# Batch-norm statistics in two parts, a relu in halves, and a last addition shared between engines, in a graph network with LSTMs on one core

## The edit

- Statistics of the first batch norm: the `bn_stats` of groups 0 to 5 are aggregated before the last groups are there, and put back as two pseudo-entries (`st_f[:, :, 0]`, with their count, mean and count times variance). Group 6 is read from SBUF as before, group 7 straight from PSUM; ScalarE copies group 7 to `z1` afterwards. The final aggregation takes five entries of six numbers in place of sixteen.
- TensorE: the transposes of the small vectors and of W2 stand between the last aggregation and the product of group 6; those of four LSTM matrices stand before the row sums of `adj`; the row sums wait for the statistics. VectorE copies W2 inside the affine step.
- Relu of group 0's first half of features: in two halves of 512 columns, with a wait for each. The loop over the first groups on TensorE and the relu loop on ScalarE have their first turns written out.
- The last rows: of four pieces, the second is added by TensorE (identity times `x_row`, plus the transposed results, in one PSUM bank) and copied out by ScalarE; VectorE adds the first one earlier and the other two at the end.
- ScalarE behind the second batch norm: other order, and one wait more.

```diff
+        st_f = at("st_f", [P, HH, 5, 6], F32, AT_R + 15 * KIB + 768)
+        HALF_COUNT = (NG - 2) * GC / 2
...
-        AT_END = [piece for _, piece in pieces]
+        AT_END = sorted(piece for _, piece in pieces)
...
+        WHOLE_ROWS = AT_END[1:2]
...
# TensorE
-            for g in range(EARLY, NG - 1):
+            for g in range(EARLY, NG - 2):
                 aggregate_1(g + 1)
                 first_product(g)
-            first_product(NG - 1)
+            aggregate_1(NG - 1)
+            pe.wait_ge(agg_tail, NG - 1 - EARLY)
             pe.wait_ge(ld_vec, 16 * 10)
-            pe.wait_ge(z1_sb, 2 * NG)
-            pe.transpose(ps[:, 5, 0:ROWS], raw_v[:, :], ident[0:ROWS, 0:ROWS]).then_inc(vec_ps, 1)
+            pe.transpose(ps[:, 1, 0:ROWS], raw_v[:, :], ident[0:ROWS, 0:ROWS]).then_inc(vec_ps, 1)
...
+            first_product(NG - 2)
+            pe.wait_ge(agg_tail, NG - EARLY)
+            for hh in range(HH):
+                pe.wait_ge(z1_sb, 2 * (NG - 2) + hh + 1)
+                for c in range(2):
+                    weights_1(NG - 1, hh, c).then_inc(last_ps, 1)
...
+            transpose_lstm((0, 2, 3))
+            pe.wait_ge(vec_read, 1)
+            pe.wait_ge(w2_sb, 1)
+            transpose_lstm((1,))
+            pe.wait_ge(z1_sb, 2 * NG)
+            pe.wait_ge(last_read, 2 * HH)
...
+            pe.wait_ge(z2_sb, 1)
+            for hh in range(HH):
+                for c in range(2):
+                    pe.wait_ge(hid_ready, c + 1 if hh == 0 else HH + 1)
+                    last = pe.matmul(ps[:, 4 + c, :], w2_t[:, hh, :], z1[:, hh, 0, c * BANK:(c + 1) * BANK],
+                                     start=hh == 0, stop=hh == HH - 1, skip_group_check=True)
...
+            def whole_rows_out(c, t, half):
+
+                bank = ROW_BANK[c, t, half]
+                bank_free(bank)
+                rows = slice(c * CB + half * GB, c * CB + (half + 1) * GB)
+                pe.matmul(ps[:, bank, :].rearrange("p (b d) -> p b d", b=GB), ident[:, :], x_row[:, rows, t, :],
+                          start=True, stop=False, skip_group_check=True)
+                pe.wait_ge(odd_ready, c + 1)
+                pe.wait_ge(h_done, UNIT[c, LAST] + 1 + (half if (c, LAST) == final_unit else 0))
+                for b in range(GB):
+                    last = pe.matmul(ps[:, bank, b * D:(b + 1) * D], sum_odd[c % 3][:, :, half * GB + b], ident[:, :],
+                                     start=False, stop=b == GB - 1, skip_group_check=True)
+                last.then_inc(out_ps, 1)
...
# ScalarE
-            hidden(NG - 1)
+            for hh in range(HH):
+                act.wait_ge(last_read, 2 * hh + 2)
+                act.activation(z1[:, hh, NG - 1, :], both(4 + 2 * hh), ACT.Copy).then_inc(z1_sb, 1)
...
+            for c in range(2):
+                hidden_relu(0, 0, slice(c * BANK, (c + 1) * BANK))
+            hidden_relu(0, 1, slice(0, GC))
...
+                def whole_rows_in(c, t, half):
+                    act.wait_ge(out_ps, PIECE[c, t, half] + 1)
+                    rows = x_row[:, c * CB + half * GB:c * CB + (half + 1) * GB, t, :]
+                    act.activation(rows, ps[:, ROW_BANK[c, t, half], :].rearrange("p (b d) -> p b d", b=GB),
+                                   ACT.Copy).then_inc(whole_rows, 1)
...
             first_rows(0, 0)
+            first_rows(0, 1)
             seed_1(0, 0)
-            first_rows(0, 1)
-            batchnormed(1, 1)
             first_aggregated_head(0, 0)
             first_rows(1, 0)
             first_aggregated_head(0, 1)
+            batchnormed(1, 1)
             first_rows(1, 1)
...
# VectorE
-            hidden_stats(NG - 1)
             dve.wait_ge(step, links["value"])
-            batchnorm_affine(1, [st1[:, hh, :, :] for hh in range(HH)], 0, HH, (R_B1, R_G1, R_BE1), bn1_ready)
+            for hh in range(HH):
+                last = dve.bn_aggr(mv[:, hh, :], st1[:, hh, 0:2 * (NG - 2), :])
+            link(last)
+            dve.wait_ge(const_ready, 5)
+            dve.tensor_copy(st_f[:, :, 0, 1:5:3], mv[:, 0:HH, 0:1].broadcast_to((P, HH, 2)))
+            link(dve.tensor_scalar(st_f[:, :, 0, 2:6:3], mv[:, 0:HH, 1:2].broadcast_to((P, HH, 2)), HALF_COUNT, None, ALU.mult))
+            dve.wait_ge(vec_ps, 1)
             dve.wait_ge(w2_ps, 1)
+            dve.tensor_copy(vec[:, :], ps[:, 1, 0:ROWS]).then_inc(vec_read, 1)
+            dve.wait_ge(vec_read, 1)
+            aggregate_tail(NG - 1)
+            for hh in range(HH):
+                dve.wait_ge(z1_sb, 2 * (NG - 2) + hh + 1)
+                for c in range(2):
+                    dve.bn_stats(st_f[:, hh, 1 + c, :], z1[:, hh, NG - 2, c * BANK:(c + 1) * BANK])
+            for hh in range(HH):
+                for c in range(2):
+                    dve.wait_ge(last_ps, 2 * hh + c + 1)
+                    dve.bn_stats(st_f[:, hh, 3 + c, :], ps[:, 4 + 2 * hh + c, :]).then_inc(last_read, 1)
+            dve.wait_ge(last_read, 2 * HH)
+            batchnorm_affine(1, [st_f[:, hh, :, :] for hh in range(HH)], 0, HH, (R_B1, R_G1, R_BE1), bn1_ready)
...
                 in_product(1)
+                add_result(*AT_END[0])
                 new_cell(1, kept_product(1))
                 half_product(0)
-                rows = list(AT_END)
-                if rows[0][0] != c:
-                    add_result(*rows.pop(0))
                 half_product(1)
-                for piece in rows:
+                for piece in AT_END[2:]:
                     add_result(*piece)
```

More of the change, by code:

```diff
@@ L187, in gnn_lstm_kernel @@
         z1_ps, z1_sb = sem("z1_ps"), sem("z1_sb")
+        last_ps, last_read, vec_read = sem("last_ps"), sem("last_read"), sem("vec_read")
         bn1_ready, bn2_ready = sem("bn1_ready"), sem("bn2_ready")
@@ L200, in gnn_lstm_kernel @@
         even_ready, odd_ready = sem("even_ready"), sem("odd_ready")
-        out_ps, row_ready = sem("out_ps"), sem("row_ready")
+        out_ps, row_ready, whole_rows = sem("out_ps"), sem("row_ready"), sem("whole_rows")
         out_done = sem("out_done")
@@ L284, in gnn_lstm_kernel @@
                 PIECE[tuple(which)] = len(PIECE)
+        WHOLE_ROWS = AT_END[1:2]
+        ROWS_READY = {}
+        for piece in PIECE:
+            ROWS_READY[piece] = sum((other in WHOLE_ROWS) == (piece in WHOLE_ROWS) for other in ROWS_READY) + 1
         def gates_of(n):
@@ L367, in _ @@
                 rows = slice(c * CB + half * GB, c * CB + (half + 1) * GB)
-                sp.wait_ge(row_ready, PIECE[c, t, half] + 1)
+                sp.wait_ge(whole_rows if (c, t, half) in WHOLE_ROWS else row_ready, ROWS_READY[c, t, half])
                 sp.dma_start(out[rows, :, :].rearrange("b (p t) d -> p t b d", t=TT)[:, t, :, :],
@@ L381, in _ @@
             pool.memset(powers[:, :], -0.5).then_inc(const_ready, 1)
+            pool.memset(st_f[:, :, 0, 0:4:3], HALF_COUNT).then_inc(const_ready, 1)
             pool.wait_ge(const_ready, 4)
@@ L584, in _, with transpose_lstm @@
             early_product(EARLY - 1)
-            for g in range(EARLY, NG - 1):
+            for g in range(EARLY, NG - 2):
                 aggregate_1(g + 1)
                 first_product(g)
-            first_product(NG - 1)
+            aggregate_1(NG - 1)
+            pe.wait_ge(agg_tail, NG - 1 - EARLY)
             pe.wait_ge(ld_vec, 16 * 10)
-            pe.wait_ge(z1_sb, 2 * NG)
-            pe.transpose(ps[:, 5, 0:ROWS], raw_v[:, :], ident[0:ROWS, 0:ROWS]).then_inc(vec_ps, 1)
+            pe.transpose(ps[:, 1, 0:ROWS], raw_v[:, :], ident[0:ROWS, 0:ROWS]).then_inc(vec_ps, 1)
             pe.wait_ge(ld_w, 48)
             for k in range(HH):
-                last = pe.transpose(ps[:, 6, k * P:(k + 1) * P], raw_2[:, k * P:(k + 1) * P], ident[:, :])
+                last = pe.transpose(ps[:, 1, P + k * P:P + (k + 1) * P], raw_2[:, k * P:(k + 1) * P], ident[:, :])
             last.then_inc(w2_ps, 1)
[L599 to L604, removed]
+            first_product(NG - 2)
[4 more added lines that the diff above has]
+                    weights_1(NG - 1, hh, c).then_inc(last_ps, 1)
+            def transpose_lstm(matrices):
+                for n in matrices:
                     for q in range(GATES):
@@ L609, in _ @@
             pe.wait_ge(ld_lstm, 16 * NMAT)
-            transpose_lstm(0, 4)
+            transpose_lstm((0, 2, 3))
+            pe.wait_ge(vec_read, 1)
             pe.wait_ge(w2_sb, 1)
-            pe.wait_ge(rs_read, 1)
+            transpose_lstm((1,))
+            pe.wait_ge(z1_sb, 2 * NG)
+            pe.wait_ge(last_read, 2 * HH)
+            for m in range(TT):
+                last = pe.matmul(ps[:, 7, 0:N], ones[:, :], adj_t[:, m, :], start=m == 0, stop=m == TT - 1)
+            last.then_inc(rs_ps, 1)
             def second_product(i, k):
@@ L618, in second_product @@
                 for hh in range(HH):
-                    pe.wait_ge(hid_ready, HH * (2 * i + k) + hh + 1)
+                    pe.wait_ge(hid_ready, HH * (2 * i + k) + hh + 2)
```

(60 more changed lines are left out.)

## What the kernel has to compute

```python
def block_1(h, adj):
    A = adj + eye; deg = A.sum(0) + A.sum(1) - diag(A)
    A_hat = A * rsqrt(deg)[:, None] * rsqrt(deg)[None, :]
    agg = einsum('nm,bmd->bnd', A_hat, h).reshape(-1, 128)
    z1 = agg @ W1.T + b1                          # 256 features
    hidden = relu(batchnorm(z1, g1, be1))
    return batchnorm(hidden @ W2.T + b2, g2, be2)

def block_2(h, adj):
    h = relu(einsum('ts,bsh->bth', adj, h @ Wg0 + bg0))
    h = relu(einsum('ts,bsh->bth', adj, h @ Wg1 + bg1))
    for p in (1, 2, 3, 4):                        # windows of p nodes
        last = lstm_last(windows(h, p))           # 4 gates, p steps
        h[:, p-1::p] = last
    return h

x = x + block_1(relu(layernorm(x)), adj)
x = x + block_2(relu(layernorm(x)), adj)
```

## The kernel as it stood

| | |
|---|---|
| median of 3 runs | 452.14 us (451.36 to 454.48) |
| profiled execution, its own time | 451.18 us |
| its span | 449.3 us |
| TensorE busy | 425.3 us (95%) |
| VectorE busy | 348.5 us (78%) |
| ScalarE busy | 316.5 us (70%) |
| GpSimd busy | 88.7 us (20%) |
| DMA, mean over the span | 25 GB/s |
| mean granted TensorE clock | 0.992 |

### Its profile

One profiled execution on the slowest core, in us unless ns is written; L12 is line 12 of the kernel. 1 busy time (PEld: TensorE's weight loads), 2 busy tenths in 40 slices (PEclk: granted clock), 3 DMA queues, 4 the chain that ended last, 5 costly groups with the idle time before them and its releaser, 6 DMA issues.

```text
span 449.3 us, 6458 instructions
## 1 busy us (share of the span) xinstructions
PE 425.3 (95%) x2257; PEld 359.0 (80%) x2257; DVE 348.5 (78%) x756; ACT 316.5 (70%) x533; POOL 88.7 (20%) x186
## 2 busy tenths in 40 slices
PE   4999987997999999999999999999999999999994
PEld 3767873446899989986788888899999898888783
DVE  5997986888687765469999787768778877867575
ACT  3876857917899887699988686667676747464453
POOL 3999300005678850000000000000000000000000
PEclk9999999996999999999999999999999999999999
DMA  8900000000000000000000000000000010111103
GB/s 266 318 16 1 1 0 1 0 1 0 0 2 1 3 0 1 1 0 0 2 0 1 1 0 1 0 2 0 2 0 25 23 48 1 48 45 30 44 23 95
DMA packets 17301, 11.30 MB, mean 25 GB/s; under 512 B 587, under 2 KB 17142, under 8 KB 17270
## 3 DMA queue, kind: packets, MB, share of 16 engines
q1 hardware_dynamic: 17270, 10.90, 8.4%
HBM read 6.71 MB, written 4.19 MB: 24 GB/s over the span
## 4 chain that ended last, share of the span: by engine, by line
PE 78%; DVE 8%; ACT 7%; POOL 4%; issue 1%; DMA 1%; DVEq 0%; ACTq 0%; POOLq 0%
PE ps L487 22%; PE ps L488 21%; PE ps L489 21%; PE ps L621 5%; PE ps L707 3%; POOL normed L426 2%; PE ps L644 1%; PE ps L511 1%; POOL lnt L454 1%; PE ps L839 1%; DVE h_lo L1599 1%; DVE gate L1692 1%; DVE gate L1579 1%; DVE lnst L1287 1%; DVE st L1343 1%
## 5 line engine op out<-in xcount | busy, mean ns | idle before, releaser
L1065 ACT ACTIVATE gate<-ps,lbias 128x512 f32<-128x512 f32 (+2 forms) x248 | 144.8, 657 | 69.5 <-PE ps L489 68.0
L487 PE MATMUL ps<-h_hi,wl_hi 128*128 128x512 f32 (+3 forms) x256 | 94.5, 369 | 1.3 <-DVE h_lo L1599 1.3
L488 PE MATMUL ps<-h_lo,wl_hi 128*128 128x512 f32 (+3 forms) x256 | 93.9, 367 | 0.0
L489 PE MATMUL ps<-h_hi,wl_lo 128*128 128x512 f32 (+3 forms) x256 | 93.7, 366 | 0.0
L487 PEld LDWEIGHTS ps<-h_hi,wl_hi 128*128 128x128 f32 x256 | 48.4, 189 | 9.7 <-DVE h_lo L1599 2.0
L1694 DVE TENSOR_TENSOR gate<-gate 128x512 f32<-128x512 f32 (+2 forms) x35 | 21.4, 610 | 42.5 <-ACT gate L1065 42.5
L489 PEld LDWEIGHTS ps<-h_hi,wl_lo 128*128 128x128 f32 x256 | 48.4, 189 | 6.9
L488 PEld LDWEIGHTS ps<-h_lo,wl_hi 128*128 128x128 f32 x256 | 48.4, 189 | 6.1
L487 PE MATMUL ps<-mid_hi,wl_hi 128*128 128x512 f32 (+3 forms) x148 | 53.2, 359 | 0.0
L489 PE MATMUL ps<-mid_hi,wl_lo 128*128 128x512 f32 (+3 forms) x148 | 52.2, 353 | 0.0
L488 PE MATMUL ps<-mid_lo,wl_hi 128*128 128x512 f32 (+3 forms) x148 | 52.2, 352 | 0.0
(11 more groups left out here) (196 smaller groups left out, 909.9 us busy)
## 6 DMA issues: line engine op xcount, KB each, us to landing
out_dram<-x_row SPq DMA_DIRECT2D x16, 256.0 KB, 2.3
x_row<-in_x_dram SPq DMA_DIRECT2D x3, 1024.0 KB, 10.5
raw_l<-in_L_gnn_Wih_dram SPq DMA_DIRECT2D x4, 256.0 KB, 6.3
raw_l<-in_L_gnn_Whh_dram SPq DMA_DIRECT2D x3, 256.0 KB, 5.2
x_row<-in_x_dram SPq DMA_DIRECT2D x2, 256.0 KB, 3.3
x_row<-in_x_dram SPq DMA_DIRECT2D x1, 512.0 KB, 5.0
raw_a<-in_adj_dram SPq DMA_DIRECT2D x1, 256.0 KB, 2.8
raw<-in_L_gnn_W_dram SPq DMA_DIRECT2D x2, 128.0 KB, 7.0
```

Source lines behind the costliest of these rows:

```text
L487: pe.matmul(dst, w_hi, m_hi, start=start, stop=False, skip_group_check=True)
L488: pe.matmul(dst, w_hi, m_lo, start=False, stop=False, skip_group_check=True)
L489: return pe.matmul(dst, w_lo, m_hi, start=False, stop=stop, skip_group_check=True)
L1065: act.activation(gate[:, u % SLOTS, f, 0:cols], ps[:, bank_of(u, f), 0:cols], ACT.Tanh if f == 2 else ACT.Sigmoid, bias=lbias[:, col:col + ...
```

## On the chip

Run time went down by 0.71%.

| | before | after |
|---|---|---|
| median | 451.99 us (8 runs, 451.06 to 454.48) | 449.53 us (8 runs, 448.2 to 449.79) |
| ratio after : before | | 0.9929, 95% interval 0.9909 to 0.9950 |
| profiled execution, span | 451.18 us, 449.3 us | 449.69 us, 447.8 us |
| mean granted clock | 0.992 | 0.992 |

The change gains 2.46 us in the medians and 1.5 us between the two profiled executions. The predicted 450.1 us lies 0.6 us above the measured median. The two sizes of the gain differ because executions of one kernel differ, and the experiments find out in what.

What follows compares the result with a forecast made beforehand. TensorE, 95% busy, was taken to set the time except at three joints. Savings of 0.85 + 0.8 + 0.4 = 2.05 us were to bring 452.14 to about 450.1 us, range 448.4 to 452.0 us.

Steps and rivals of the forecast that it cites:

- first norm: First batch norm: later statistics, shorter aggregation and relu in halves together save 0.85 us, which reaches the end.
- order behind the second norm: ScalarE behind the second batch norm: with two steps moved, TensorE's next aggregates start about 1 us earlier; 0.8 us counted.
- end: Last rows: of three adds of 1.88 us, one goes to ScalarE and one moves ahead; 0.4 us saved.
- The shorter aggregation: First batch norm: aggregating 30 elements takes an estimated 0.45 us in place of 1.04 us, 0.6 us less.
- The relu in halves: First batch norm: first matmul released after some 0.65 us in place of 1.25 us, of which 0.55 us counts.
- The statistics: First batch norm: VectorE sets their end, put 0.3 us later because three transposes stand ahead of group 6's product.
- The forecast slower way: TensorE's weight transposes and row sums wait on VectorE, ScalarE's group rows come late: 453.1 us; over 1% slower 0.04.

## Afterwards

### Why the prediction was right, and where it was wrong

**The outcome and its cause.** The kernel went from 451.99 to 449.53 us (2.46 us, 0.7%). The main cause is the shorter chain at the first batch norm, between its last statistics and the first second-layer product. With that part alone in place the kernel took 449.57 us against 452.21 us (ratio 0.9942, 0.9921 to 0.9963), as fast as the whole change to within the spread. At equal, full TensorE clock the stretch from the first norm's aggregation to the second norm's shift fell from 35.00 to 33.34 us, 1.66 us; 0.1 us of that is lost again ahead of the aggregation, as the statistics end that much later. The new end gives 0.40 us (6.28 to 5.88 us from VectorE's last 512-column product into `sum_odd` to the last addition; three of the four traces with the old end have the first number, the fourth 6.46 us with a low clock in its last transposes, and every trace with the new end has the second, to 0.01 us). The new order on ScalarE gives nothing that the runs can show.

**The sum was right, two of its terms were not.** Predicted were 2.05 us as 0.85 (first norm) + 0.8 (order behind the second norm) + 0.4 (end). At full clock the runs show 1.56 + 0.0 + 0.40 = 1.96 us. That the total came out was luck: the errors cancelled, and the total alone would have hidden both.

**First norm, predicted 0.85 us, measured 1.56 us** (1.66 us behind the start of the aggregation, less 0.1 us ahead of it). Term by term:

- The shorter aggregation was predicted at 0.6 us and gave it: two `bn_aggr` took 1.04 us over 96 elements and 0.44 us over 30.
- The relu in halves was predicted at 0.55 us and gave 0.43 us: the half took 0.82 us, not 0.65 us, where the whole took 1.25 us. With the relu put back into one piece the stretch took 33.78 instead of 33.34 us. Writing out the first turn of TensorE's loop gave 0.07 us more: from the end of the relu to the product it is 0.14 us in place of 0.21 us.
- The statistics were predicted to end 0.3 us later, because three transposes delay the product before. Measured from the `bn_stats` of group 5, the eight last ones start 0.55 us later (6.17 in place of 5.62 us) and end 0.1 us later (11.24 to 11.27 us in place of 11.15 to 11.17 us). The prediction took VectorE for what set their end. It was ScalarE: before, the last two `bn_stats` started when its copy of the last product was done (64.25 + 1.03 us in the chain of waits), and each of the pairs had stood behind such a copy. Reading from PSUM took the copy out of the chain, which made up for some 0.45 us of the later start. It did not make `bn_stats` itself faster: the median of one is 0.68 us from either memory.
- Not seen at all: 0.43 us between GpSimd's root (of the variance) and VectorE's scale, which is multiplied from it. Before, the scale started 0.47 us after the root had ended, in the changed kernel 0.04 us. It stood in the chain of waits of the kernel before as "issue", 0.40 us, on the critical path, and the prediction did not use it. With the copy of W2 taken out of the wait, VectorE idled 0.62 us and still went on 0.11 us after the root; so it is not idleness. It goes with the copy of the small vectors from PSUM that the change moved out of this step: the three kernels that have it there wait 0.46 to 0.47 us, the six others 0.03 to 0.11 us, and at the second norm, where no kernel has it, the kernel before waits 0.10 us at the same line. No run moves that copy alone, so this cause is likely, not shown.
- Not counted either: ScalarE's relu starts 0.20 us behind the start of the shift in place of 0.38 us, which gives 0.18 us. The change wrote out the first turn of its loop, which is the likely reason; no run separates it.

0.60 + 0.43 + 0.07 + 0.43 + 0.18 is 1.71 us. At full clock the first second-layer product starts 3.03 us behind the start of the aggregation in place of 4.73 us, 1.70 us sooner, of which 1.66 us reach the second norm.

**Order behind the second norm, predicted 0.8 us, measured none.** This is the step that failed. The prediction read 1.20 us of ScalarE's idle time before the seed (its copy of the bias rows into a PSUM bank) as a fault of the order. It was TensorE at half clock: in that execution the granted clock was 0.50 from 106 to 110 us, and the work that frees the seed's bank took 1.95 + 1.20 us in place of 1.19 + 0.71 us. With the new order alone the kernel took 452.64 us against 452.21 us (ratio 1.0008, 0.9985 to 1.0031), and with the old order put back into the changed kernel 449.11 us. At full clock the stretch from the second norm's shift to the first second-layer graph product takes 18.44 to 18.47 us with either order, since GpSimd's statistics set the start of each group of rows. The 0.78 us by which the two profiled executions differ here (19.51 and 18.73 us) is the place of the low clock, not the change; what the order is worth when the clock falls as late as there is the one case that no trace shows. The page "TensorE: Matmul & The Clock Gate" of the Trainium skill (Part 1: The HAM clock gate) says that TensorE runs at one of two levels, 1.2 or 2.4 GHz, and that "the default state is throttled, and activity releases the throttle"; the traces agree, with stretches at 0.50 and 1.00 of full clock, and around the two norms each low one begins within 2 us of the end of an idle time of TensorE of 2.2 to 2.7 us. The page also says that the same kernel runs a different amount of slow work at its start from one execution to the next; the traces show such a difference in the middle of the kernel, and the next point gives its size.

**What the clock adds to the timed gain.** The chain and the end account for 1.96 us of the 2.46 us; 0.5 us are left. The mean granted clock of the single executions tells where they come from. At a mean clock of 0.992, six executions of the kernel before took 451.33 to 451.90 us and six of the changed kernel 449.08 to 449.74 us; the medians, 451.55 and 449.53 us, are 2.0 us apart, close to the 1.96 us. They differ in how often the mean clock is lower: of 40 executions of the kernel before 22 have 0.990 or less and took 451.83 to 454.36 us, of the eight of the changed kernel one (449.79 us). That TensorE's gap at the first norm is behind this shows when it is filled with idle transposes: the old kernel's median fell from 452.31 to 451.65 us and its highest time from 454.35 to 451.92 us, with no work moved. The falls are also cheaper after the change: one there took 3.05 us in a trace of the old code (38.05 against 35.00 us) and 1.38 us in the changed kernel (34.72 against 33.34 us), where the clock was back after 72 us and not after 77 us. How much of the 0.5 us is fewer falls and how much cheaper ones stays open, as the mean clock doesn't tell where a fall lay: with the copy of W2 moved ahead five of seven executions have 0.989 or less, at 448.55 to 450.99 us. In the profiled pair the falls lay the other way (none at the first norm before, one after), and the pair shows 1.5 us only.

**The forecast slower way did not come true, but one of its parts is real.** The prediction feared the weight transposes and row sums on TensorE ahead of the first product. At full clock they cost nothing: the row sums end just when the relu's first half lets the product go. With the copy of W2 moved ahead, they ended 0.90 us before the product, and it still started 0.96 us behind the relu's start, as without that move (68.41 to 69.37 us). At the low clock they do hold the product: it starts 1.65 us behind the relu's start (68.71 to 70.36 us), and most of the won time is lost: the changed kernel's relu was 1.20 us earlier than before, its product 1.00 us and the last second-layer products 0.27 us (95.23 against 95.50 us).

### What to carry to other kernels

Before idle time is read as a fault of the order, look at the granted clock of the engine that ends it: here 1.20 us of waiting were a half clock, and reordering gained nothing. At a barrier between long stretches of one engine's work, follow the chain of waits line by line, the small "issue" entries too: here five small terms (0.60, 0.43, 0.43, 0.18 and 0.07 us) made up the gain at the norm. Ask there which engine released the last instruction: VectorE was busy, but it was ScalarE's copy of 1.03 us that set the end of the statistics. Where single traces differ by less than a fall of the clock costs (1 to 3 us here), cut the span into stretches and compare only those that ran at the same clock.

### What the runs showed of the hardware that was not expected

- The granted clock fell behind idle time of TensorE in some executions and not in others of the same code: after a gap of 2.2 us in the changed kernel (0.65 and 0.50 from 68 to 72 us), but not after the same gap in the kernel with the first norm's change alone. The gap of 2.73 us of the kernel before was not followed by a fall in its own trace, and was in that of the same code with another order behind the second norm (0.50 from 72 to 76 us).
- A `bn_stats` over 128x512 took as long from PSUM as from SBUF (0.68 us each in the median). Four in a row took 2.48 us from PSUM and 2.46 us from SBUF; the 2.65 us of the rows at the first norm hold a wait between the pairs.

```profile
42.37 2.46 DVE L1343 BATCH_NORM_STATS2 st<-z 128x6 f32<-128x512 f32 x4
```

- VectorE went on 0.46 to 0.47 us after GpSimd's root in three kernels and 0.03 to 0.11 us after it in the others; the place of a 43-column copy from PSUM was the difference in code, the mechanism stays open.
